# Attention over sorted edges: the running-maximum scan carries the reset, one difference and two Relu passes feed the exponentials

## The edit

The array of penalties marks, instead of the first edge of a segment, its last edge. The scan computes (state max x) + penalty instead of (state + penalty) max x, so its result, read one column earlier, is already the maximum before an edge with the reset applied. Per half, the addition of the penalty (512 columns) falls away, and the difference of two rows against the maximum (1024 columns) becomes one difference (512 columns), x less the maximum before. ScalarE makes of it Relu(d) and Relu(-d), 512 columns each, and takes exp(-gap) of both (1024 columns). Per chunk VectorE issues 2 instructions fewer, and ScalarE 4 more.

```diff
--- before.py
+++ after.py
@@ -288,7 +288,7 @@
             st.did(nc.vector.scalar_tensor_tensor(m["end_s"][:], cnt[:], float(FAR), at_s[:], ALU.mult, ALU.add))
             st.did(nc.vector.scalar_tensor_tensor(m["end_b"][:], m["ends_not"][:], float(FAR), at_b[:], ALU.mult, ALU.add))
             st.did(tt(start_pos[:], starts[:], pos_b[:], ALU.mult))
-            ts(pen[:], starts[:], PEN, None, ALU.mult).then_inc(pen_in, 1)
+            ts(pen[:], m["ends"][:], PEN, None, ALU.mult).then_inc(pen_in, 1)
             st.wait()
             nc.vector.tensor_copy(bare[:, 0:1], lanes.head[:, ET - 1:ET]).then_inc(bare_in, 1)
             nc.vector.tensor_copy(bare[:, 1:2], lanes.tail[:, 0:1]).then_inc(bare_in, 1)
@@ -397,9 +397,9 @@
     weights, sel = sb("att_w", [D + 1, 4 * P]), sb("att_sel", [P, D])
     ef, pen = sb("att_ef", [D + 1, 2, W]), sb("att_pen", [P, 2, W], BF16)
     hs, hb = sb("att_hs", [P, 2, C, D * D]), sb("att_hb", [P, 2, W])
-    mxv = sb("att_mxv", [P, 2, 3, W])
-    arg, ab = sb("att_arg", [P, 2, 2, W]), sb("att_ab", [P, 2, 2, W])
-    top = sb("att_top", [P, 2, 2, W + 1])
+    xv = sb("att_xv", [P, 2, 2, W])
+    arg, gap, ab = sb("att_arg", [P, 2, W]), sb("att_gap", [P, 2, 2, W]), sb("att_ab", [P, 2, 2, W])
+    before = sb("att_before", [P, 2, 2, W + 1])
     den, num = sb("att_den", [P, 2, 2, W]), sb("att_num", [P, 2, 2, W])
     part, ratio = sb("att_part", [P, 2, W]), sb("att_ratio", [P, 2, W])
     logd, inv = sb("att_log", [P, 2, W]), sb("att_inv", [P, 2, W])
@@ -414,7 +414,7 @@
     one = lambda *names: (sem(f"att_{n}") for n in names)
     consts, state_in, zeros_in, filled, own = one("consts", "state_in", "zeros_in", "filled", "own")
     hs_in, hb_out, hb_in, w_out, x_done, pen_read = one("hs_in", "hb_out", "hb_in", "w_out", "x_done", "pen_read")
-    args_in, exp_done, part_in, den_in, log_in, inv_in = one("args_in", "exp_done", "part_in", "den_in", "log_in", "inv_in")
+    args_in, gaps_in, exp_done, part_in, den_in, log_in, inv_in = one("args_in", "gaps_in", "exp_done", "part_in", "den_in", "log_in", "inv_in")
     ratio_in, out_in, rows_in, endi_in = one("ratio_in", "out_in", "rows_in", "endi_in")
     at_b = io["dst_ext"][1:1 + EP].rearrange("(p t) -> p t", p=P)
     xs, t0 = (d[n].rearrange("(t p) w -> p t w", p=P) for n in ("xs", "t0"))
@@ -590,7 +590,10 @@
 
             def exponentials(c, u):
                 act.wait_ge(args_in, 2 * c + u + 1)
-                nc.scalar.activation(ab[:, u], arg[:, u], ACT.Exp).then_inc(exp_done, 1)
+                nc.scalar.activation(gap[:, u, 0], arg[:, u], ACT.Relu).then_inc(gaps_in, 1)
+                nc.scalar.activation(gap[:, u, 1], arg[:, u], ACT.Relu, scale=-1.0).then_inc(gaps_in, 1)
+                act.wait_ge(gaps_in, 2 * (2 * c + u) + 2)
+                nc.scalar.activation(ab[:, u], gap[:, u], ACT.Exp, scale=-1.0).then_inc(exp_done, 1)
 
             def inverse(c, k, u):
 
@@ -645,7 +648,7 @@
             nc.vector.memset(zeros[:], 0.0).then_inc(zeros_in, 1)
 
             for u in range(2):
-                nc.vector.memset(top[:, u, 1, W:W + 1], 0.0).then_inc(state_in, 1)
+                nc.vector.memset(before[:, u, 1, W:W + 1], PEN).then_inc(state_in, 1)
                 nc.vector.memset(den[:, u, 1, W - 1:W], 0.0).then_inc(state_in, 1)
                 nc.vector.memset(num[:, u, 1, W - 1:W], 0.0).then_inc(state_in, 1)
             v.wait_ge(state_in, 6)
@@ -654,31 +657,27 @@
                 c, i, k = at(0)
                 if k == 0:
                     st.start_pass(i)
-                was = [top[:, u, 1 - k, W:W + 1] for u in range(2)]
-                now = [top[:, u, k] for u in range(2)]
+                was = [before[:, u, 1 - k, W:W + 1] for u in range(2)]
+                now = [before[:, u, k] for u in range(2)]
                 for u in range(2):
                     v.wait_ge(hb_in, 2 * c + u + 1)
                     v.wait_ge(w_out, 2 * c + u + 1)
-                    tt(mxv[:, u, 1:3], p_w[u][:], hb[:, u:u + 1].to_broadcast([P, 2, W]), ALU.mult).then_inc(x_done, 1)
+                    tt(xv[:, u], p_w[u][:], hb[:, u:u + 1].to_broadcast([P, 2, W]), ALU.mult).then_inc(x_done, 1)
                     st.did(nc.vector.tensor_copy(now[u][:, 0:1], was[u]))
                 v.wait_ge(pen_in[k], (i + 1) * DMA)
-                for u in range(2):
-                    v.wait_ge(x_done, 2 * c + u + 1)
-                    st.did(scan(now[u][:, 1:W + 1], pen[:, k], mxv[:, u, 1], was[u], ALU.add, ALU.max))
+                v.wait_ge(x_done, 2 * c + 1)
+                st.did(scan(now[0][:, 1:W + 1], xv[:, 0, 0], pen[:, k], was[0], ALU.max, ALU.add))
+                v.wait_ge(x_done, 2 * c + 2)
+                scan(now[1][:, 1:W + 1], xv[:, 1, 0], pen[:, k], was[1], ALU.max, ALU.add).then_inc(pen_read, 1)
                 st.wait()
-                st.did(tt(mxv[:, 0, 0], now[0][:, 0:W], pen[:, k], ALU.add))
-                tt(mxv[:, 1, 0], now[1][:, 0:W], pen[:, k], ALU.add).then_inc(pen_read, 1)
-                st.wait()
-                tt(arg[:, 0], mxv[:, 0, 0:2], now[0][:, 1:W + 1].rearrange("p (o x) -> p o x", o=1).to_broadcast([P, 2, W]),
-                   ALU.subtract).then_inc(args_in, 1)
+                tt(arg[:, 0], xv[:, 0, 0], now[0][:, 0:W], ALU.subtract).then_inc(args_in, 1)
                 v.wait_ge(pen_read, c + 1)
-                tt(arg[:, 1], mxv[:, 1, 0:2], now[1][:, 1:W + 1].rearrange("p (o x) -> p o x", o=1).to_broadcast([P, 2, W]),
-                   ALU.subtract).then_inc(args_in, 1)
+                tt(arg[:, 1], xv[:, 1, 0], now[1][:, 0:W], ALU.subtract).then_inc(args_in, 1)
                 if at(-1):
                     ratios(*at(-1))
                 for u in range(2):
                     v.wait_ge(exp_done, 2 * c + u + 1)
-                    tt(part[:, u], mxv[:, u, 2], ab[:, u, 1], ALU.mult).then_inc(part_in, 1)
+                    tt(part[:, u], xv[:, u, 1], ab[:, u, 1], ALU.mult).then_inc(part_in, 1)
                     scan(den[:, u, k], ab[:, u, 0], ab[:, u, 1], den[:, u, 1 - k, W - 1:W],
                          ALU.mult, ALU.add).then_inc(den_in, 1)
                     v.wait_ge(part_in, 2 * c + u + 1)
@@ -1695,7 +1694,7 @@
 
 
 
-STEPS_FT, STEPS_AT, STEPS_MS, STEPS_GF, STEPS_NB, STEPS_NG = 6, 14, 114, 14, 34, 40
+STEPS_FT, STEPS_AT, STEPS_MS, STEPS_GF, STEPS_NB, STEPS_NG = 6, 10, 114, 14, 34, 40
 
 INPUTS = ("x", "src_s", "dst_s", "next_s", "src_b", "dst_ext", "src_rows", "ef_t", "ea_t", "wgt", "w_att", "root_w",
           "edge_w", "w1", "b1", "w2", "b2", "w1b", "w2b", "w3", "b3", "wl1", "bl1", "wl2", "bl2", "wl3", "ident", "sel", "before",
```

## The program it belongs to

```python
w_m = (efeat @ W_msg + b_msg).reshape(E, in_f, -1)
w_a = (efeat @ W_attn + b_attn).reshape(E, in_f, -1)
h_src = feat[src][:, :, None]
e1 = w_m * h_src
e2 = w_a * h_src
seg_max = jax.ops.segment_max(e2, dst, num_segments=N)
ex = jnp.exp(e2 - seg_max[dst])
denom = jax.ops.segment_sum(ex, dst, num_segments=N)
attn = ex / denom[dst]
ft = jax.ops.segment_sum(e1 * attn, dst, num_segments=N)
return ft.sum(axis=1)
```

## The kernel as it stood

| what | us |
|---|---|
| median of 3 runs (lowest, highest) | 7210.77 (7209.69, 7217.3) |
| span of the profiled execution | 7217.8 |
| VectorE busy in it | 4246.3 (59%) |
| GpSimd busy in it | 4273.4 (59%) |
| TensorE busy in it | 3391.3 (47%) |
| ScalarE busy in it | 1237.5 (17%) |
| 900 to 1200 us, inside the attention stage: VectorE, GpSimd, ScalarE busy | 269.66, 237.30, 120.36 |

### One profiled run, no edit

How to read it: one execution, slowest core, us unless ns; L and a number is a source line. 1 busy time by engine, 2 the same in 40 slices (tenths; PEclk the granted TensorE clock), 3 DMA queues, 4 the chain that set the end, 5 groups by cost and what they waited for, 6 DMA issues and landing times. The chain is left out here.

```text
span 7217.8 us, 60077 instructions
## 1 busy us (share of the span) xinstructions
PE 3391.3 (47%) x11892; PEld 1929.7 (27%) x11892; DVE 4246.3 (59%) x9678; ACT 1237.5 (17%) x2818; POOL 4273.4 (59%) x3924
## 2 busy tenths in 40 slices
PE   1777676767211111128840002215531115999999
PEld 0444444444111111115530001102210113444444
DVE  7998898888755555546651123335665654444443
ACT  1434333433100000000000000000000002333333
POOL 1777777777688888877747757747745772000000
PEclk9999999999999999999999999999999999777777
DMA  5222222222222222210011111122216662111110
GB/s 208 52 52 54 52 52 52 54 52 51 58 32 31 31 31 38 31 7 11 11 24 7 6 23 7 7 42 13 13 8 161 128 122 82 46 51 46 51 46 27
DMA packets 610279, 337.16 MB, mean 47 GB/s; under 512 B 489000, under 2 KB 573954, under 8 KB 608951
## 3 DMA queue, kind: packets, MB, share of 16 engines
q1 hardware_dynamic: 386832, 257.54, 12.8%
q0 software_dynamic: 169344, 55.81, 9.6%
q10 hardware_dynamic: 54054, 23.29, 1.2%
HBM read 190.08 MB, written 152.49 MB: 47 GB/s over the span
## 5 line engine op out<-in xcount | busy, mean ns | idle before, releaser
L550 PE MATMUL p_w<-att_ef,att_w 17*128 17x512 f32 x784 | 704.1, 1075 | 401.4 <-DMA att_ef<-in_ef_t 329.4
L764 POOL DMA_INDIRECT l_nodes<-ms_total,ms_to x392 | 617.0, 1574 | 134.5 <-issue 120.8
L795 PE MATMUL p_ms<-one_only,ms_same_before 128*128 128x49 bf16 x392 | 85.7, 219 | 1071.1 <-DVE ms_same_before L884 1071.1
L506 POOL DMA_INDIRECT att_xdr<-in_x,att_xdi x392 | 500.4, 1277 | 119.5 <-issue 119.5
L497 POOL DMA_INDIRECT att_xsr<-x_and_h,att_xsi x392 | 409.7, 1045 | 267.4 <-DMA att_xsi<-in_src_s 148.6
L1305 POOL DMA_INDIRECT final_nodes<-fs_rows,fs_idx x392 | 404.0, 1031 | 253.5 <-DMA fs_rows<-t3c_rows 133.6
L515 POOL DMA_INDIRECT att_nodes<-att_rows,att_end x392 | 456.0, 1163 | 127.1 <-issue 125.4
L1124 POOL DMA_INDIRECT gf_rows<-t_rows,gf_idx x392 | 373.4, 952 | 193.3 <-issue 125.0
L1124 POOL DMA_INDIRECT g_rows<-t3b_rows,g_idx x392 | 372.3, 950 | 186.1 <-issue 125.3
L749 POOL DMA_INDIRECT ms_a<-att_nodes,ms_idx x392 | 396.4, 1011 | 138.5 <-issue 104.6
L1124 POOL DMA_INDIRECT g_rows<-t3a_rows,g_idx x392 | 372.3, 950 | 170.7 <-issue 124.2
(11 more groups left out here) (282 smaller groups left out, 8436.1 us busy)
## 6 DMA issues: line engine op xcount, KB each, us to landing
final_nodes<-att_zeros SPq DMA_DIRECT2D x98, 512.0 KB, 2.7
ng_f<-final_nodes SPq DMA_DIRECT2D x56, 896.0 KB, 4.5
ms_srow<-in_src_rows SPq DMA_DIRECT2D x28, 896.0 KB
x_and_h<-ft_row ACTq DMA_DIRECT2D x14, 896.0 KB, 3.6
att_pen<-pen_row SPq DMA_DIRECT2D x98, 128.0 KB, 3.3
t3c_rows<-y SPq DMA_DIRECT2D x1, 12544.0 KB
fs_rows<-t3c_rows SPq DMA_DIRECT2D x28, 448.0 KB
nb_a<-att_nodes SPq DMA_DIRECT2D x28, 252.0 KB
```

The source lines that it names most:

```text
L506: nc.gpsimd.indirect_dma_start(out=xd_rows[:, k, t, :], out_offset=None, in_=io["x"][:, :], in_offset=bass.IndirectOffsetOnAxis(ap=xd_idx[ ...
L550: mm = nc.tensor.matmul(p_w[u][:, q, :], weights[:, (2 * q + u) * P:(2 * q + u + 1) * P], ef[:, k, :], start=True, stop=True)
L764: nc.gpsimd.indirect_dma_start(out=d["a1"][:, :], out_offset=bass.IndirectOffsetOnAxis(ap=to_idx[:, g, t:t + 1], axis=0), in_=total[:, g, ...
```

## A guess before measuring

The prediction took GpSimd's indirect DMAs in the attention stage, with stalls from VectorE, as the bound: 17.7 us per chunk, 98 times 0.36 or 35 us more, gives 7246 us, range 7145 to 7335.

## Measured

The kernel needs nearly the same time, 0.5% more.

The changed kernel took 7253.96 us (median of 4 runs, 7225.49 to 7258.75), the kernel before 7210.23 us (7206.53 to 7217.3) beside it: a ratio of 1.005, 95% interval 1.0035 to 1.0064. The profiled execution of the changed kernel took 7225.5 us, span 7223.7, and is thus the fastest of the first four.

What follows compares the result with a forecast made beforehand.

Steps and rivals of the forecast that it cites:

- GpSimd sets the pace, busy time on VectorE is worth nothing: Attention stage: GpSimd waits for no engine, about 17.4 us per chunk; 2.6 us per chunk off VectorE gains nothing by busy time.
- Running VectorE instructions with two SBUF inputs hold a DMA until they end: Attention stage: such VectorE instructions stall GpSimd, some 2.2 us of 17.4 us per chunk; undisturbed, a GpSimd instruction takes 0.95 us.
- just ahead: GpSimd starts falling just before the beginnings of two or three 1.2 us scans: a chunk takes about 17.0 us.
- just behind: GpSimd starts falling just after the beginnings of two or three 1.2 us scans: a chunk takes about 18.4 us.
- The stall of 1.0 us on the long difference goes, and the Relu passes move the scans of sums into the way: Per attention chunk: one 1.0 us stall goes; exponentials ready 1.25 us later make scans meet GpSimd's starts in another phase.
- A chunk of 17.7 us, midway between 17.0 and 18.4, and 0.36 us more than before: Attention stage: midpoint of the two phase cases; 98 times 0.36 us gives 35 us more.
- the forecast of 7246 us: Whole kernel time predicted, 35 us more than before; slower by over 0.2% given chance 0.53.
- the base: Chunk time of the kernel before in the attention stage, put at about 17.4 us, from which the 0.36 us increase was counted.
- the assumption that a stall ends with the instruction that it began in: Attention stage: a GpSimd instruction held by a VectorE difference lasts until that has ended plus the usual 0.9 us.
- That the later exponentials make the loss: Attention stage: two Relu passes delay each exponential 1.25 us, shifting scans against GpSimd's starts; chunk 17.7 us, 35 us more in all.

## Review

### Why the prediction was right, and where it was not

The main cause of the outcome: in the attention stage GpSimd's 12 indirect DMAs per chunk set the pace, and a DMA that begins behind the start of a VectorE instruction with two SBUF inputs, by more than some 0.03 us, is held until that instruction ends, or longer. The change takes work off VectorE, which was not the limit, and only rearranges these stalls: they came to 2.50 us per chunk before and 2.64 after, in the first trace of each (12 DMAs less 12 times 0.95 us, mean of 90 chunks). With one input of each such instruction in PSUM (the attention values are then wrong, counts and waits the same), at unchanged durations on VectorE, every DMA but the first (1.11 us) took 0.94 to 1.02 us and the whole 6991.4 us against 7254 for the changed kernel; the kernel before, treated so, took 7058.4. Without stalls the change is therefore a gain of 67 us. What makes it a loss is mainly one new stall, a gather held through four short instructions in a row: with just these four reading one input from PSUM, the changed kernel took 7165.7 us against 7220.1 for the kernel before on the same chip. With all stalls the changed kernel lost 44 us in one comparison (ratio 1.005, 1.0035 to 1.0064), nothing that could be resolved in a second (1.0018, 0.9995 to 1.0041), and 40 to 62 us in single executions on a third chip (7269.2 and 7278.2 against 7216.0 and 7228.8).

- **GpSimd sets the pace, busy time on VectorE is worth nothing.** Right. VectorE lost about 232 us of busy time in the whole program, and got it back as waits, most of all for exponentials (114.8 us in 500, in place of 40.1); all idle time between GpSimd's DMAs in the middle of the stage stayed its own issue of 0.30 us.
- **Running VectorE instructions with two SBUF inputs hold a DMA until they end.** Right for the kernel before, where every one did. A DMA begun 0.07 us behind a 1.2 us difference took 1.96 us; after, one begun 0.07 us behind a 1.2 us scan took 1.98; with the scan's second input in PSUM, one begun in its middle took 0.99. The forecast also set "just ahead" against "just behind" the beginning of such an instruction, and rightly. In the trace of before, from 290 to 1840 us, 91 DMAs began at most 0.03 us behind one and took 0.94 to 1.02 us, though the instruction was running; 127 began 0.045 to 0.09 us behind and took 1.43 to 1.99. One that went through, beside the first long difference:

```profile
1011.63 1.26 DVE L672 TENSOR_TENSOR att_arg<-att_mxv,att_top 128x1024 f32<-128x1024 f32 x1
1011.64 0.95 POOL L497 DMA_INDIRECT att_xsr<-x_and_h,att_xsi  x1 [0.30 <-issue]
```

The Trainium skill, page "SBUF — State Buffer", section "Who interferes with whom", says that a VectorE instruction with two SBUF inputs contends with a GpSimd instruction that reads SBUF. The traces agree: these indirect DMAs have their indices in SBUF, and are held. The same section reports a probe in which `tensor_tensor` did not stall DMA, and infers as the reason that such an instruction takes the read side of the shared ports and descriptor generation needs the write side. Here a two-input difference did stall indirect DMAs, to 1.96 us, and the measurement decides. Whether it is the reading of the indices that is held, no run here shows.

- **The stall of 1.0 us on the long difference goes, and the Relu passes move the scans of sums into the way.** Right. The first sums of a chunk begin 5.04 us behind its last gather of source rows (median) in place of 3.85, the gathers of target rows fell to 0.94 us each, and the scatters took on 0.35, 1.0 and 0.5 us. The Relu passes alone, added to the kernel before, cost 83 us (7290.5 against 7207.0).
- **A chunk of 17.7 us, midway between 17.0 and 18.4, and 0.36 us more than before.** The mean in the first trace was 17.70, and the forecast of 7246 us was 8 us under the measured 7254, but both by luck. First, the base was too low. The sum took some 17.34 us for a chunk of the kernel before, where its own rows give 12 times 501.3 / 343, or 17.54, and the mean of 90 chunks was 17.56. From there 17.7 us would have meant 14 us more, about 7224. The increase that the forecast put at 0.36 us per chunk was 0.14 in the first trace, and 0.3 to 0.4 in the traces of two longer executions. Second, no chunk is uniformly 17.7: most last 17.3 us, as most did before, and 16 to 30 of 90 in a trace last 19.3. The step that failed is the assumption that a stall ends with the instruction that it began in. Nothing in the trace of before spoke against it: in the same 1550 us all 337 DMAs that began more than 0.045 us behind such an instruction, with over 0.2 us of it left, ended 0.75 to 0.88 us after its end. In the changed kernel four short instructions in a row (two differences, two ratios, of 0.6 us each) held a gather for all their 2.3 us, in 16 to 31 of 98 chunks. With just those four reading PSUM the kernel took 7165.7 us beside 7228.2 for the changed kernel on the same chip, ratio to the kernel before 0.9932, and such chunks were gone.
- **The whole time.** It depends on more than the forecast counted. The attention stage took 1754 to 1782 us in four traces of the changed kernel and 1749 to 1758 in two of the one before, 14 us longer on average, and the rest of the program varied by up to 41 us from trace to trace, with TensorE's granted clock, which no theory here connects with the change.
- **That the later exponentials make the loss.** Too simple. With the change on VectorE alone, and exponentials as early as before (the first sums again 3.85 us behind the last gather; attention values wrong), the kernel took 7380.5 us, 173 us more than before and 127 us more than the changed kernel on another chip: 83 gathers were held through the four short instructions. Each half of the change is a loss by itself (83 and 173 us), and together they nearly cancel: the outcome is one of phase, not a sum of two prices.

What stays open is why a waiting DMA gets in between the two differences in some chunks and behind the last ratio in others. What the traces do show is that a few hundredths of a microsecond go with it. In the four traces of the changed kernel 184 last gathers began behind the first difference: of the 69 that began at most 0.042 us behind it, 64 were held through all four instructions, and of the 42 that began more than 0.048 us behind, one. With the change on VectorE alone the gathers that were held began 0.004 to 0.017 us ahead of the first difference, and ten that began 0.008 to 0.018 us ahead were held by 0.55 us only.

Also open is how much of the 44 us between the medians of the first comparison is this stage's, since its longer executions left no trace. An estimate: their mean granted clock was 0.960 or 0.961, that of the traced execution 0.961, and they took 25 to 33 us more, so the clock does not account for it. The traced one had 17 held gathers; 14 more go with 25 us in the stage, so some 30 in each of the longer ones would do, as many as the two long executions on the third chip had (31 and 30). Why one comparison should have more of them than the other, nothing shows.

### What to carry to other kernels

When GpSimd's indirect DMAs set the pace, look in the timeline at which VectorE instruction runs when a long one begins, and count its inputs in SBUF: an instruction with two is a possible stall, and saving VectorE's time elsewhere moves stalls but need not remove them. Price the stalls by a run with one input in PSUM (here 149 us in the kernel before, 7207.0 less 7058.4, and some 240 to 260 in the changed one, 7228.2 or 7254.0 less 6991.4 on different chips, against the 67 us that the change is worth without them), and try to remove two-SBUF-input instructions, the short ones that stand in a row above all, before shortening VectorE's chain. In such a loop each engine's starts depend on the other's, and the effects of parts did not add up here (83 and 173 us apart, 44 and 8 together in the two comparisons): time the parts together.

### What the runs showed of the hardware that was not expected

A waiting indirect DMA is not always let in between two VectorE instructions: it was held for 2.3 us through four back-to-back instructions (3.24 to 3.31 us in all, 0.95 undisturbed), each of 0.6 us, while between scans of 1.2 us it got in after one (1.98 us). Whether a gather was held through the four short ones or by the first alone went with a start some 0.01 us earlier or later. VectorE's product with one input in PSUM (1.22 us) held no DMA up: of 178 DMAs that began inside one between 290 and 1840 us in the trace of before, none took 0.1 us more. And one kernel's executions fall apart by how often the hold occurs, 16 to 31 times, with 25 us between them in one stage.
